# First attention loaded by batch with its scores a batch ahead; second mixture adding to gathered output rows

## The diff under test

The first phase no longer loads x; the attention loads x, ctx and its transpose by batch, takes statistics two batches ahead, computes the scores of a batch before the output product of the batch ahead of it, and takes the router's statistics of each batch right behind its addition. In the second mixture a slot row also carries the token's eight gated weights and its number (524 numbers, not 512). x with the bias term is stored to the output first; each job then gathers its tokens' output rows, adds its weighted results, and scatters them back, before the next job gathers. The last phase is gone, as is the store over the slots.

```diff
 load_constants
-            sp.dma_start(t.x[:, :, :], d["x"].rearrange("b (t p) d -> p (b t) d", p=P)).then_inc(const_in, 16)
-            sp.wait_ge(const_in, 96)
+            sp.wait_ge(const_in, 80)

 layer0_attention, sync
+            def load_x(b):
+                sp.dma_start(t.x[:, ST * b:ST * b + ST, :], d["x"][b, :, :].rearrange("(t p) d -> p t d", p=P)).then_inc(x_in[b], 16)
...
+            for b in range(2):
+                load_x(b)
+                load_cn(b)
+                load_ct(b)
+            for b in range(2, B):
+                load_x(b)
+                sp.wait_ge(score_ready, DC * (b - 1))
+                load_cn(b)
+                sp.wait_ge(ctx_scaled, DC * (b - 1))
+                load_ct(b)
 gpsimd
+            for b in range(B + 2):
+                if b < B:
+                    pool.wait_ge(stats_ready, b + 1)
+                    find_rstd(b, mv, rstd)
+                    pool.sem_inc(rstd_ready, 1)
+                if b == 0:
+                    pool.memset(t.zero[:, :], 0.0).then_inc(zero_ready, 1)
+                if b >= 2:
+                    pool.wait_ge(after_ready, b - 1)
+                    find_rstd(b - 2, t.mv, t.rstd)
 vector
-            row_stats(dve, Serial(dve, dve_step, 0, ROW_STATS), t, stats6)
-            dve.sem_inc(stats_ready, 1)
-            dve.wait_ge(rstd_ready, 1)
+            def stats(b):
+                dve.wait_ge(x_in[b], 16)
+                for i in range(ST * b, ST * b + ST):
+                    step.later(dve.bn_stats(stats6[:, i, :], t.x[:, i, :]))
+                step.all()
+                for i in range(ST * b, ST * b + ST):
+                    step.later(dve.bn_aggr(mv[:, i, :], stats6[:, i, :]))
+                step.all()
+                dve.sem_inc(stats_ready, 1)
...
+            stats(0)
+            normalise(0)
+            stats(1)
+            for b in range(B):
+                softmax(b)
+                if b + 1 < B:
+                    normalise(b + 1)
+                if b + 2 < B:
+                    stats(b + 2)
+                if b >= 1:
+                    add_output(b - 1)      # adds to x, then the same statistics of the new x
+            add_output(B - 1)
 scalar: zero_slots of a batch now behind its four exponentials, not ahead of them
 tensor
+            for b in range(B):
+                scores(b)
+                if b:
+                    outputs(b - 1)
+            outputs(B - 1)

 route_and_share: row_stats and row_rstd gone

 route1
-            for k in range(K1):
-                slot = over(t.addr[:, :, k])
-                step(dve.tensor_tensor(taken[:, :, 0:E1], place[:, :, :], slot, ALU.is_equal))
-                step(dve.tensor_tensor(taken[:, :, 0:E1], taken[:, :, 0:E1], expd[:, :, :], ALU.mult))
-                step(dve.reduce_sum(t.weight[:, :, k], taken[:, :, 0:E1], axis=AX.X))

 experts1, sync: x goes out ahead of the jobs
+            for i in range(TT):
+                sp.wait_ge(x_added, i + 1)
+                sp.dma_start(d["out"][i // ST, i % ST * P:(i % ST + 1) * P, :], t.x[:, i, :]).then_inc(out_set, 16)
...
                         sp.wait_ge(tp_ready, JT * (job - 1))
+                        sp.sem_inc(rows_used, 1)
+                        sp.wait_ge(meta_ready, 2 * (job - 1))
                         sp.dma_start(xs[p][:, :, :], slots_of(job)).then_inc(xs_in[p], 16)
 gpsimd
+            def add_rows(job, p):
+                pool.wait_ge(meta_ready, 2 * (job + 1))
+                pool.sem_inc(adding, 1)
+                for s in range(JT):
+                    pool.indirect_dma_start(out=before[p][:, s, :], out_offset=None, in_=out_rows,
+                                            in_offset=bass.IndirectOffsetOnAxis(ap=token[p][:, s:s + 1], axis=0),
+                                            bounds_check=T - 1, oob_is_err=False).then_inc(before_in, 16)
+                pool.wait_ge(eo_ready, 2 + JT * (job + 1))
+                pool.sem_inc(adding, 1)
+                for s in range(JT):
+                    pool.indirect_dma_start(out=out_rows, out_offset=bass.IndirectOffsetOnAxis(ap=token[p][:, s:s + 1], axis=0),
+                                            in_=eo[p][:, s, :], in_offset=None, bounds_check=T - 1, oob_is_err=False).then_inc(stored, 16)
+                pool.wait_ge(stored, 16 * JT * (job + 1))
 scalar
-                    def store(m):
-                        act.wait_ge(eo_ready, 2 + JT * (job + 1))
-                        act.dma_start(slots_of(job, m), eo[p][:, 0:m, :]).then_inc(stored[p], 16)
 vector, at the start of each job: token numbers and weights out of the rows
+                dve.wait_ge(xs_in[p], 16 if j is None else 16 * (j + 1))
+                if j is not None:
+                    dve.wait_ge(stored, 16 * JT * (job - 1))
+                dve.tensor_scalar(skip[p][:, :], slot_at[:, :], t.job_rows[:, ds(job, 1)], float(T), ALU.is_ge, ALU.mult).then_inc(skip_ready, 1)
+                dve.tensor_copy(weight[p][:, :], xs[p][:, :, ds(e + MIXCOL, 1)].rearrange("p s o -> p (s o)")).then_inc(meta_ready, 1)
+                dve.wait_ge(skip_ready, job + 1)
+                dve.tensor_tensor(token[p][:, :], xs[p][:, :, TOKCOL], skip[p][:, :], ALU.max).then_inc(meta_ready, 1)
...
+                dve.wait_ge(before_in, 16 * JT * (job + 1))
                 for s in range(m):
                     dve.wait_ge(out_done, JT * job + s + 1)
-                    dve.tensor_copy(eo[p][:, s, :], po[(JT * p + s) % 2][:, :]).then_inc(eo_ready, rest(m, s))
+                    dve.scalar_tensor_tensor(out=eo[p][:, s, :], in0=po[(JT * p + s) % 2][:, :], scalar=weight[p][:, s:s + 1], in1=before[p][:, s, :],
+                                             op0=ALU.mult, op1=ALU.add).then_inc(eo_ready, rest(m, s))

-def combine_and_store(nc, t, d):
```

More of the change, by code:

```diff
@@ L43 @@
 MJ = (T + JC - 1) // JC
+MIXCOL = D
+TOKCOL = D + E1
+RJ = D + E1 + 4
 LIMIT, ALPHA = 7.0, 1.702
@@ L157, in _ @@
         def _(act):
-            act.wait_ge(const_in, 96)
+            act.wait_ge(const_in, 80)
             act.activation(t.gates[:, :], raw[:, :], ACT.Tanh)
@@ L179, in layer0_attention @@
         stats6 = ph.sb("stats6", [P, TT, 6])
+        after6 = ph.sb("after6", [P, TT, 6])
+        mv = ph.sb("mv", [P, TT, 2])
+        rstd = ph.sb("rstd", [P, TT])
         nmax = ph.sb("nmax", [P, DC])
@@ L185, in layer0_attention @@
         out = [ph.ps(f"out{s}", [P, D]) for s in range(ST)]
[L186 to L190, removed]
+        x_in = [ph.sem(f"x_in{b}") for b in range(B)]
+        cn_in = [ph.sem(f"cn_in{p}") for p in range(2)]
+        ct_in = [ph.sem(f"ct_in{p}") for p in range(2)]
+        stats_ready, rstd_ready, after_ready, q_ready, score_ready, bias_ready, prob_ready = ph.sems(
+            "stats_ready rstd_ready after_ready q_ready score_ready bias_ready prob_ready")
+        ctx_scaled, out_ready, x_added, dve_step, pool_step, zero_ready = ph.sems(
+            "ctx_scaled out_ready x_added dve_step pool_step zero_ready")
         block = ctx.enter_context(nc.Block())
@@ new lines, in load_cn, with load_ct @@
+            def load_cn(b):
+                sp.dma_start(cn[b % 2][:, :, :], d["ctx"][b, :, :].rearrange("(t p) d -> p t d", p=P)).then_inc(cn_in[b % 2], 16)
+            def load_ct(b):
+                sp.dma_start(ct[b % 2][:, :, :], d["ctx_t"][b, :, :].rearrange("(c p) s -> p c s", p=P)).then_inc(ct_in[b % 2], 16)
+            for b in range(2):
[8 more added lines that the diff above has]
+                load_ct(b)
@@ L203, in _, with find_rstd @@
         @block.gpsimd
         def _(pool):
[L205 to L210, removed]
+            step = Serial(pool, pool_step, 0, 4 * B)
+            def find_rstd(b, mean_var, to):
+                at = slice(ST * b, ST * b + ST)
+                step(pool.tensor_scalar(t.vareps[:, at], mean_var[:, at, 1], EPS, None, ALU.add))
+                step(pool.tensor_tensor(to[:, at], t.vareps[:, at], t.minus_half[:, at], ALU.pow))
@@ L212, in _ @@
+            for b in range(B + 2):
[8 more added lines that the diff above has]
+                    find_rstd(b - 2, t.mv, t.rstd)
+            step.close()
         @block.vector
         def _(dve):
-            row_stats(dve, Serial(dve, dve_step, 0, ROW_STATS), t, stats6)
@@ L215, in _ @@
-            dve.sem_inc(stats_ready, 1)
-            dve.wait_ge(rstd_ready, 1)
-            steps = 2 * DC
-            def normalise(b, p):
-                for s in range(ST):
[L222 to L231, removed]
+            step = Serial(dve, dve_step, 0, B * (2 * DC + 4 * ST))
@@ new lines, in stats, with stats_after @@
+            def stats(b):
[7 more added lines that the diff above has]
+                dve.sem_inc(stats_ready, 1)
+            def stats_after(b):
+                dve.wait_ge(x_added, ST * b + ST)
+                for i in range(ST * b, ST * b + ST):
+                    step.later(dve.bn_stats(after6[:, i, :], t.x[:, i, :]))
+                step.all()
```

(175 more changed lines are left out.)

3 lines of the change are left out of this document (removed).

## The program it belongs to

```python
x = x + tanh(g_xattn[0]) * L0_xattn(layernorm(x), ctx, ctx)
#   scores[d,e] = sum_s q[s,d] k[s,e] / sqrt(512); softmax over d; out[s,d] = sum_e attn[d,e] v[s,e]
x = x + tanh(g_ffn[0]) * L0_ffn(layernorm(x))
#   64 experts, top 6, capacity 384, width 352, plus a shared network of width 704
x = x + tanh(g_xattn[1]) * L1_xattn(layernorm(x), mask, ctx)
#   32 heads of 16, rope, 256 tokens by 256 keys, plus a gated second softmax over ctx
x = x + tanh(g_ffn[1]) * L1_ffn(layernorm(x))
#   8 experts, top 2, no capacity:
#     gate, up = (h @ gate_up[e] + bias)[..., ::2], [..., 1::2], both clamped at 7
#     eo = ((up + 1) * gate * sigmoid(1.702 * gate)) @ down[e] + down_bias
#     out[token] = sum over its two experts of mix[token, e] * eo
```

## Where the time went without the edit

| what | value |
|---|---|
| median of three runs | 3202.9 us |
| the profiled execution: time, span | 3198.75 us, 3197.0 us |
| PE busy | 2769.8 us (87%) |
| DVE, ACT, POOL busy | 1246.3, 1041.4, 1108.3 us |
| granted TensorE clock, mean | 0.937 |
| granted clock 20 to 160 us; 160 to 180; 180 to 200; 200 to 240 | 1.00; 0.58; 0.56; 1.00 |
| granted clock 3120 to 3140 us; 3140 to 3197 | 0.76; 0.50 |
| DMA share 2620 to 2660 us; 3140 to 3160; 3160 to 3180 | 0.79; 0.56; 0.88 |

### Its profile

How to read it: one execution, slowest core, us unless ns; L and a number is a source line. 1 busy time by engine, 2 the same in 40 slices (tenths; PEclk the granted TensorE clock), 3 DMA queues, 4 the chain that set the end, 5 groups by cost and what they waited for, 6 DMA issues and landing times. The chain is left out here.

```text
span 3197.0 us, 54090 instructions
## 1 busy us (share of the span) xinstructions
PE 2769.8 (87%) x15206; PEld 1865.0 (58%) x15207; DVE 1246.3 (39%) x3878; ACT 1041.4 (33%) x3134; POOL 1108.3 (35%) x1555
## 2 busy tenths in 40 slices
PE   5879989999999999994899889889898677998881
PEld 2354437877777777773666656566565444555550
DVE  4442111111111111111676666666667642333323
ACT  1120001111111111111777667667678411121110
POOL 0024702323232223222666566565565431000004
PEclk9979999999999999997999999999999858999995
DMA  5497616777777777766254252441523033344335
GB/s 222 175 391 300 245 63 197 241 226 230 222 226 223 212 210 230 225 168 178 68 143 106 46 137 65 99 118 33 137 69 72 2 144 130 122 168 162 125 116 162
DMA packets 209863, 511.99 MB, mean 160 GB/s; under 512 B 24616, under 2 KB 67880, under 8 KB 199392
## 3 DMA queue, kind: packets, MB, share of 16 engines
q1 hardware_dynamic: 151424, 361.13, 35.3%
q0 software_dynamic: 33392, 81.19, 10.3%
q10 hardware_dynamic: 24816, 67.02, 5.9%
HBM read 327.04 MB, written 182.22 MB: 159 GB/s over the span
## 5 line engine op out<-in xcount | busy, mean ns | idle before, releaser
L1127 POOL TENSOR_SCALAR q_prob<-q_prob,q_norm 128x256 f32<-128x256 f32 x1024 | 492.6, 499 | 410.1 <-DVE q_norm L1361 410.1
L708 POOL DMA_INDIRECT rows_added<-e_eo,e_back x129 | 200.3, 1553 | 746.5 <-DVE e_eo L808 706.2
L866 PE MATMUL e_po<-e_wd,e_h 128*128 128x512 f32 (+1 forms) x774 | 343.6, 593 | 1.8 <-issue 1.3
L307 PE MATMUL q_tps<-g_ident,q_prob 128*128 128x128 f32 x2048 | 288.5, 286 | 44.1 <-POOL q_prob L1127 43.1
L851 PE MATMUL e_pg<-e_xt,e_wg 128*128 128x224 f32 (+6 forms) x1536 | 311.1, 345 | 6.8 <-DVE e_h L802 3.8
L854 PE MATMUL e_pu<-e_xt,e_wu 128*128 128x224 f32 (+6 forms) x1536 | 310.6, 345 | 0.0
L745 ACT ACTIVATE e_sg<-e_pg 128x192 f32<-128x192 f32 (+6 forms) x192 | 66.3, 347 | 715.8 <-PE e_pg L851 532.0
L851 PEld LDWEIGHTS e_pg<-e_xt,e_wg 128*128 128x128 f32 (+1 forms) x1536 | 267.1, 181 | 51.0 <-issue 35.2
L1346 DVE CUSTOM_DVE_ANT_0 q_masked<-q_score,q_mask 128x256 f32<-128x256 f32 x512 | 196.2, 420 | 258.3 <-PE q_score L1500 205.1
L307 PEld LDWEIGHTS q_tps<-g_ident,q_prob 128*128 128x128 f32 x2048 | 227.8, 145 | 111.6 <-POOL q_prob L1127 69.2
L1248 ACT ACTIVATE q_prob<-q_masked,q_ntop 128x256 f32<-128x256 f32 x512 | 256.6, 502 | 69.9 <-DVE q_ntop L1359 69.1
(11 more groups left out here) (247 smaller groups left out, 3962.3 us busy)
## 6 DMA issues: line engine op xcount, KB each, us to landing
e_wg<-in_w_gate SPq DMA_DIRECT2D x64, 704.0 KB, 4.2
e_wu<-in_w_up SPq DMA_DIRECT2D x64, 704.0 KB, 6.5
expert_slots<-z_zero SPq DMA_DIRECT2D x32, 1160.0 KB, 30.0
e_xs<-expert_slots ACTq DMA_DIRECT2D x63, 580.0 KB, 7.3
e_wd<-in_w_down SPq DMA_DIRECT2D x128, 256.0 KB, 8.0
q_ks<-split SPq DMA_DIRECT2D x128, 256.0 KB, 8.1
x_wgu<-in_gate_up SPq DMA_DIRECT2D x15, 2048.0 KB, 8.9
split<-q_high SPq DMA_DIRECT2D x80, 256.0 KB, 2.6
```

What stands on the lines that cost most here:

```text
L307: mm = pe.transpose(psum[:, c * P:(c + 1) * P], src[:, c * P:(c + 1) * P], t.ident[:, :])
L708: pool.indirect_dma_start(out=d["y"], out_offset=bass.IndirectOffsetOnAxis(ap=back[p][:, s:s + 1], axis=0), in_=eo[p][:, s, :], in_offset= ...
L866: mm = pe.matmul(po[(CT * p + s) % 2][:, :], h[p][0:m, k, s * P:(s + 1) * P], wd[p][0:m, k, :], start=(k == 0), stop=(k == NF - 1))
L1127: pool.tensor_scalar(half, half, norm[u % 2][:, k:k + 1], 1.0, ALU.mult, ALU.mult).then_inc(prob_ready, 1)
```

## Timing with the edit

Faster: a run takes 3.0% less time than it did.

The changed kernel takes 3103.36 us (median of 4 runs, 3098.77 to 3105.07) against 3200.35 us for the kernel before beside it: ratio 0.9695, 95% interval 0.9676 to 0.9714, or 97.0 us less. The profiled executions have spans of 3103.3 and 3197.0 us, 93.7 us apart.

A forecast was written before the change was run, and what follows sets the result against it. The prediction took TensorE as nearly the bound in the first attention and full in the shared network. Gains of 38 us there and at the router plus net 48 at the end made 86 less, rounded to 3114 us, range 3094 to 3134.

The forecast's parts named there:

- Start of the first attention near 15 us, 18 us earlier: First attention: with x loaded by batch, two tiles, not sixteen, precede the first matmul; start moves from 33.2 to near 15 us.
- Scores a batch ahead: First attention: fills 11.5 us of TensorE waits for scaled context, opens a gap of about 5 us; 6 us gained.
- Router's statistics inside the attention: Before the router's transposes: of 17.1 us idle, some 7 stay for last additions and barrier; 10 us gained.
- Perhaps 4 us from a shorter spell of low clock in the router: Router: perhaps 4 us more gained, added to the 34 us from the first attention and router.
- The expert stream and second attention only shift: Between the two changed stretches: expert stream and second attention should only shift, with no gain or loss counted.
- Tail of 68 us becomes 10, 58 gained: Behind the last expert copy: one weighted addition, three scatters and a landing remain, some 10 us of 68; 58 gained.
- The scatter-then-gather chain of 18 us: Between second-mixture jobs: additions wait about 18 us; three-tile jobs hide it, three one-tile jobs show 2 to 3 us each.
- the output stores cost 3: Second mixture: the initial output stores compete with the scatters, costing 3 us.
- The job loop's other time: Second mixture's job loop: beyond the chain and the competing output stores, the prediction listed no change before the tail.
- The way to slower: Second mixture: chain of 18 us bare in all 15 jobs, 270 us against 96 of gains, near 3375 us; slower 0.025.

## Afterwards

### Why the prediction was right in sum, and where its steps failed

The main cause of the 97 us: work in a row went away at both ends of the kernel, about 70 us net, and moved code gave some 20 us more. In the profiled executions, 93.7 us apart, the first attention and the way to the router's transposes became 36.3 us shorter, and the stretch behind the last job 52.3 us, 7.4 of which were a stop of VectorE; the stretch ahead of the first job became 5.1 us longer and the jobs themselves 5.8 (409.0 us against 403.2 for the old jobs without stops). That is 36.3 + 44.9 - 5.1 - 5.8 = 70.3 us. Moved code took away the stops of VectorE, 38.3 us in the job loop and 7.4 behind it, and added 26.1 us to the second attention: 19.6 us net. The 3.8 us that are left lie between the router and the second attention.

Two kernels without VectorE's stops and without the second stops bear this out: the kernel before with 64 idle memsets on VectorE took 3150.6 us, the changed kernel with 24 idle matmuls on TensorE 3066.8 us. Of the 83.8 us between them the same stretches at both ends give 72 us; 14.7 us lie in the second attention (997.9 and 983.2 us), whose source is the same, and stay unexplained.

- **Start of the first attention near 15 us, 18 us earlier.** Right: 14.7 us, 18.5 earlier, since only two tiles of x stand before the first matmul.
- **Scores a batch ahead: 11.5 us of waits filled, a new gap of 5, 6 us gained.** Right: the attention's matmuls took 116.8 instead of 125.0 us, the waits for the scaled context fell to 0.0, and the new gap was 3.8 us: the second batch's queries were made at 26.1 us, behind the first softmax, and its scores began at 27.2 us. Two other runs with the same attention took 118.6 and 119.1 us, so the gain is 6 to 8 us.
- **Router's statistics inside the attention: 10 of 17 us gained.** Right: from the last output matmul to the router's transposes 8.1 us instead of 17.7. The idle time left is 7.5 us, but the prediction gave all of it to the last additions and the barrier: its last 1.3 us went to the landing of a load of the router's constants, at 139.6 us, behind the first normalised rows at 138.3.
- **Perhaps 4 us from a shorter spell of low clock in the router.** Not seen: from the router's first transposes to the shared network's last matmul 286.5 us against 286.6; other runs took 282.3 us with the old attention and 283.4 with the new. The granted clock was 0.50 from 140 to 160 us; TensorE had sat idle for 7.5 us ahead, instead of 17.1.
- **The expert stream and second attention only shift.** This step failed. The second attention became 26.1 us longer with the same source, because its loop on TensorE had moved: behind each of five jumps back a second wait of up to 6.6 us came, 33.0 us in all. With 24 tiny unused matmuls ahead of the loop it took 983.2 instead of 1020.6 us. It came with the first part of the change: with the attention and router alone changed the stretch was 1019.2 us, with the second mixture alone 990.7.
- **Tail of 68 us becomes 10, 58 gained.** The mechanism was right, its size off: 15.9 us stay, 52.3 gained. From the start of the last scatter's issue to the end it took 3103.3 - 3091.7 = 11.6 us, where 1.4 and a landing of 4.6 had been taken; no queue moved anything behind 3094 us, so some 9 us follow the last transfer, and the profile shows no work in them. Some 7 of the 68.2 us were a stop and no work: with the 64 memsets ahead of VectorE's job loop the old tail took 60.8 us, and from the last result's start to GpSimd's first work in the last phase 6.1 instead of 13.5 us, with 1 packet of instructions on the queue of VectorE's stops instead of 8.
- **The scatter-then-gather chain of 18 us shows 2 to 3 us in each one-tile job, and the output stores cost 3.** The chain was longer: from the end of one job's last result at 2820.4 us to the next job's addition at 2843.7 it was 23.2 us, and the three one-tile jobs waited 33.6 us in all. The sum had left out that a load of 3 MB of weights, issued at 2819.8 us, shares the DMA engines with it (63.6% of their time from 2818 to 2836 us, against 13.5% for the chain's queue): the last chain, from 3073.7 to 3087.4 us with no weights left to load, took 13.6 us. It cost little, as TensorE was already at the next job: it waited 6.6 us for VectorE over the whole loop. Without stops the new mixture took 406.6 to 409.0 us for the 15 jobs, the old one 403.2 to 403.5, so 3 to 6 us; the stretch up to the first job is 5.1 us longer.
- **The job loop's other time was taken as given.** This was the second miss. The kernel before lost 59.0 us of VectorE's time in six stops at the loop's jumps back, which left TensorE idle and its clock low. These stops went with the change, but not through its logic: 64 memsets of an unused tile ahead of the loop took them out of the old kernel (441.5 to 403.2 us), and with the new logic in nearly the old place the loop took 451.5 us.
- **The way to slower,** the chain bare in all 15 jobs, did not come: only three of 37 additions waited for gathered rows.

The forecast of 3114 us (3094 to 3134) held, and in part by luck: of the 86 us in its sum the planned work gave about 70, 13 us less than forecast at the tail, and the two misses, some 46 us gained by VectorE's stops and 26 us lost in the second attention, together made up for more than that.

### What to carry to other kernels

Before a large edit is costed, list the "issue" waits at each loop's jump back on every engine: they may vanish or double when any code ahead of the loop grows, and a few dozen idle instructions ahead of it show what they are worth. Such a stop can also stand in the profile as a wait for a transfer that had landed before; what the program asks for at that point tells the two apart. Compare versions with these waits equal on both sides, or the place of the code is booked as gain or loss of the edit. Here a read-add-write chain of some 23 us through HBM between jobs cost 3 to 6 us over 15 jobs, since TensorE had the next job's first product to do meanwhile.

### What the runs showed of the hardware that was not expected

- A jump back in a loop stopped TensorE for about 5 to 7 us in each of five turns of the second attention in every version, and the place of the loop decided on a second stop of up to 6.6 us.
- On VectorE such stops reached 12.9 us and occurred at every second job from the fifth on, or not at all, by the place of the loop; 28 packets on an instruction queue went with them. The Trainium skill, "Runtime: NRT & Kernel Launch", Instruction fetch mechanics, says that an engine fetches the next page while it executes the current one. The second stop on TensorE, after one score product and six transposes, fits a fetch that came too late: one packet of queue q8, kind "instruction", lies in it. That the stop is this fetch is not shown beyond that.
- 24 matmuls of 8 columns that compute nothing made the kernel 36.6 us faster.
